# Second graph layer: one gather per tile of edges into 64 slots, with the slot of an item read from a table

## The edit

- A tile of 128 edges is gathered once, into slot (tile modulo 64). The source indices are laid out by tile instead of by item, for which the first stage loads the source list a second time in another layout.
- TensorE and ScalarE find an item's slot at run time: for each group of six a packed word gives the first tile and the offsets of the others.
- ScalarE copies the logit column of each item, one column at a time, into a small tile `raw`, from which VectorE reads it.
- SyncE waits for every four tiles that have landed and passes that on as `landed`; it waits until the items of four slots are done, by a table, and passes that on as `slots_free`, for which GpSimd waits.
- The last groups have three items instead of six.
- The ring and the experts' weights share one tile; both halves of the weights are loaded after the last item.

```diff
@@ -52,6 +52,13 @@
 ITEMS = TW + J - 1
 GW = -(-ITEMS // UW)
 assert GW % SW == 0
+RING = 64
+UT = 4
+TG = -(-TW // UT)
+RG = RING // UT
+ISSUED = 2
+ENDING = [((GW - SW + k) * UW, UW) for k in range(SW - 4)]
+ENDING += [(i, min(UW // 2, ITEMS - i)) for i in range((GW - 4) * UW, ITEMS, UW // 2)]
...
+                pool.memset(tile_i[LAST[0]:LP], 0).then_inc(zeroed, 1)
+                whole, last, rest = LAST
+                tiles = io["src"][0:last * 4 * QW].rearrange("(p k q) -> p k q", k=4, q=QW)
+                act.dma_start(tile_i[0:whole], tiles[0:whole]).then_inc(tile_in, 16)
+                act.wait_ge(zeroed, 1)
+                act.dma_start(tile_i[whole:last], tiles[whole:last]).then_inc(tile_in, 16)
+                act.dma_start(tile_i[last:LP].rearrange("p k q -> p (k q)")[:, 0:rest],
+                              io["src"][last * 4 * QW:E1].unsqueeze(0)).then_inc(tile_in, 16)
...
-                for rows, bank in ((src_rows, parts[1]), (src_lo, parts[2])):
-                    for k in range(I4):
-                        ins = pe.transpose(bank[:, k * 128:(k + 1) * 128], rows[:, k, :], c.ident[:])
+                for k in range(4):
+                    pe.transpose(parts[1][:, k * LP:(k + 1) * LP], tile_rows[:, k, :], c.ident[0:LP, 0:LP])
+                for k in range(I4):
+                    ins = pe.transpose(parts[2][:, k * 128:(k + 1) * 128], src_lo[:, k, :], c.ident[:])
...
@@ -686,6 +704,7 @@
                 link(v.tensor_tensor(below_w[:], spread(last_f[:], 2, [LP, 4, J]), spread(edge_of[:], 1, [LP, 4, J]), ALU.is_lt))
                 v.tensor_reduce(whole[:], below_w.rearrange("p k w -> p w k"), AX_X, ALU.add).then_inc(whole_ready, 1)
                 v.wait_ge(whole_summed, 1)
+                first = tab.first
                 link(v.tensor_tensor(first[:], looked[2][:, 0:J], c.row[:, 0:J], ALU.add))
...
+                v.wait_ge(tile_in, 48)
+                v.tensor_copy(tile_rows[:], tile_i[:])
...
-                v.tensor_copy(tab.src_i[:], parts[1][:])
+                v.tensor_copy(tab.src_i[:, 0:4 * LP].rearrange("q (p k) -> q k p", k=4),
+                              parts[1][:, 0:4 * LP].rearrange("q (k p) -> q k p", p=LP))
...
         self.up_w = K * self.hc * 128
-        self.w1 = m.sb("w1_all", [128, experts, self.up_w + self.hc])
-        self.w2 = m.sb("w2_all", [128, experts, self.hc, D])
+        n1, n2 = experts * (self.up_w + self.hc), experts * self.hc * D
+        self.both = m.sb("w_all", [128, max(n1 + n2, room)])
+        self.w1 = self.both[:, 0:n1].rearrange("p (e f) -> p e f", e=experts)
+        self.w2 = self.both[:, n1:n1 + n2].rearrange("p (e k f) -> p e k f", e=experts, k=self.hc)
...
-        half_ring = lambda w: w[:, 0:SW // 2 * UW * ZF].rearrange("p (s u f) -> p s u f", s=SW // 2, u=UW)
-        rings = (half_ring(c.wts.w1.rearrange("p e f -> p (e f)")), half_ring(c.wts.w2.rearrange("p e k f -> p (e k f)")))
-        ring = lambda s: rings[s // (SW // 2)][:, s % (SW // 2), :, :]
+        ring = c.wts.both[:, 0:RING * ZF].rearrange("p (s f) -> p s f", f=ZF)
...
+        raw = m.sb("raw", [QW, 2, UW])
...
-        size = lambda g: min(UW, ITEMS - g * UW) if isinstance(g, int) else UW
+        LOOPS, EACH = GW // SW - 1, SW * UW
+        tiles_of = lambda tg: min(UT, TW - tg * UT)
...
+        def tiles_from(engine, q):
+            pack = engine.value_load(t_pack_i[0:1, some(q, 1)], min_val=0, max_val=2 ** 24 - 1)
+            return pack, pack & 511
+
+        def tile_of(pack, t0, u):
+            return (t0 + ((pack >> (9 + 3 * (u - 1))) & 7) if u else t0).with_bounds(min_val=0, max_val=TW + UW)
+
+        def row_of(pack, t0, u):
+            slot = (tile_of(pack, t0, u) & (RING - 1)).with_bounds(min_val=0, max_val=RING - 1)
+            return ring[:, bass.ds(slot, 1), :].squeeze(1)
...
-                sp.wait_ge(part_ready, (GW - SW // 2) * UW)
+                sp.wait_ge(free_ready, 1)
+                for tg in range(TG):
+                    ahead = tg + ISSUED
+                    if RG <= ahead < TG:
+                        sp.wait_ge(part_free, sp.value_load(free_i[ahead:ahead + 1, 0:1], min_val=1, max_val=ITEMS + PART))
+                        sp.sem_inc(slots_free, 1)
+                    sp.wait_ge(gathered[tg % RG], 16 * (UT * (tg // RG) + tiles_of(tg)))
+                    sp.sem_inc(landed, 1)
+                sp.wait_ge(part_ready, ITEMS)
                 for e in range(NE1):
                     c.wts.load_up(sp, io, e)
-                sp.wait_ge(part_ready, ITEMS)
-                for e in range(NE1):
                     c.wts.load_down(sp, io, e)
                 sp.wait_ge(router.norm.xl_ready, router.ahead)
...
-                for g in range(GW):
-                    s = g % SW
-                    if g >= SW:
-                        pool.wait_ge(part_free, PART + (g - SW + 1) * UW)
-                    for u in range(size(g)):
-                        at = bass.IndirectOffsetOnAxis(ap=tab.src_i[:, g * UW + u:g * UW + u + 1], axis=0)
-                        pool.indirect_dma_start(ring(s)[:, u, :], None, c.z_table, at).then_inc(gathered[s], 16)
-                    if g == 0:
+                for tg in range(TG):
+                    if tg >= RG:
+                        pool.wait_ge(slots_free, tg - RG + 1)
+                    for u in range(tiles_of(tg)):
+                        t = tg * UT + u
+                        at = bass.IndirectOffsetOnAxis(ap=tab.src_i[:, t:t + 1], axis=0)
+                        pool.indirect_dma_start(ring[:, t % RING, :], None, c.z_table, at).then_inc(gathered[tg % RG], 16)
+                    if tg == 1:
                         pool.partition_all_reduce(most[:, 0:2], c.most_of[:, 0:2], 128, bass.bass_isa.ReduceOp.max).then_inc(most_out, 1)
...
-                        pe.wait_ge(prob_ready, g * UW + (u + 1))
-                        pe.wait_ge(part_free, g * UW + (u + 1))
-                        ins = pe.matmul(part[bank][0:P, 0:D + 1], prob[:, half, u, :], ring(s)[:, u, 0:D + 1], start=True, stop=True)
+                def group(i0, n, half, q, u0, bank0):
+                    pack, t0 = tiles_from(pe, q)
+                    for u in range(n):
+                        pe.wait_ge(prob_ready, i0 + (u + 1))
+                        pe.wait_ge(part_free, i0 + (u + 1))
+                        ins = pe.matmul(part[(bank0 + u) % PART][0:P, 0:D + 1], prob[:, half, u, :], row_of(pack, t0, u0 + u)[:, 0:D + 1],
+                                        start=True, stop=True)
                         ins.then_inc(part_ready, 1)
 
-                with pe.Fori(0, GW // SW - 1) as b:
-                    for s in range(SW):
-                        group(b * SW + s, s, s % 2)
-                for s in range(SW):
-                    group(GW - SW + s, s, s % 2)
+                pe.wait_ge(packs_ready, 1)
+                with pe.Fori(0, LOOPS) as b:
+                    for k in range(SW):
+                        group(b * EACH + k * UW, UW, k % 2, b * SW + k, 0, k * UW)
+                for n, (i0, size) in enumerate(ENDING):
+                    group(i0, size, n % 2, i0 // UW, i0 % UW, i0)
                 pe.wait_ge(part_free, ITEMS + PART)
...
-                def exps(g, half):
+                def exps(g, n, half):
                     act.wait_ge(below_ready, g + 1)
-                    act.activation(ex[:, half, 0:size(g)], below[:, half, 0:size(g)], ACT.Exp).then_inc(ex_ready, 1)
-
-                with act.Fori(0, GW // 2 - 1) as b:
-                    for s in range(2):
-                        exps(b * 2 + s, s)
-                for s in range(2):
-                    exps(GW - 2 + s, s)
+                    act.activation(ex[:, half, 0:n], below[:, half, 0:n], ACT.Exp).then_inc(ex_ready, 1)
+
+                def raws(n, half, q, u0):
+                    pack, t0 = tiles_from(act, q)
+                    last = (tile_of(pack, t0, u0 + n - 1) >> 2) + 1
+                    act.wait_ge(landed, last.with_bounds(min_val=1, max_val=TG + 1))
+                    for u in range(n):
+                        ins = act.copy(raw[:, half, u:u + 1], row_of(pack, t0, u0 + u)[:, D + 1:D + 2])
+                    ins.then_inc(raw_ready, 1)
+
+                act.wait_ge(packs_ready, 1)
+                raws(UW, 0, 0, 0)
+                with act.Fori(0, LOOPS) as b:
+                    for k in range(SW):
+                        exps(b * SW + k, UW, k % 2)
+                        raws(UW, (k + 1) % 2, b * SW + (k + 1), 0)
+                for n, (i0, size) in enumerate(ENDING):
+                    exps(LOOPS * SW + n, size, n % 2)
+                    if n + 1 < len(ENDING):
+                        i0, size = ENDING[n + 1]
+                        raws(size, (n + 1) % 2, i0 // UW, i0 % UW)
                 router.scalar(act, c, (looked, part[0:2]))
...
+                flat = lambda ap: ap.rearrange("o g u -> o (g u)")
+                link(v.memset(t_row[:], 1.0))
```

(142 more changed lines are left out.)

## The program it belongs to

```python
z = h @ W.T                                  # h: 3125 nodes x 256
z_src, z_dst = z[src], z[dst]                # 50000 edges
logits = z_src @ a_src + z_dst @ a_dst + e_feat @ a_e
e = jax.nn.leaky_relu(logits, 0.2)
m = jax.ops.segment_max(e, dst, num_segments=N)
ex = jnp.exp(e - m[dst])
denom = jax.ops.segment_sum(ex, dst, num_segments=N)
alpha = ex / denom[dst]
h_out = jax.ops.segment_sum(alpha[:, None] * z_src, dst, num_segments=N)
...
x = x + _L0_gnn_ref(_layernorm(x), ...)
x = x + _L0_ffn_ref(_layernorm(x)[None], ...)[0]
x = x + _L1_gnn_ref(_layernorm(x), edge_attr_64, L1_gnn_W, L1_gnn_A, src, dst)
x = x + _L1_ffn_ref(_layernorm(x)[None], ...)[0]
```

## Where the time went without the edit

| what | value |
|---|---|
| time of the profiled execution | 1700.02 us |
| its span | 1698.1 us |
| busy: PE, DVE, ACT, POOL | 1256.9, 1237.6, 367.1, 906.6 us |
| gathers of z_table (POOL, L1936) | 415, from 837.3 us |
| addition to the accumulator (DVE, L2056) | 415, mean 426 ns |
| one-hot matrix (DVE, L2043) | 415, mean 399 ns |
| product (PE, L1960) | 830 matmuls for 415 items, mean 508 ns |
| logits, three operations for each group (DVE) | from 906.6 us, about 165 ns each |
| exponential (ACT, L1975) | 70, mean 207 ns |
| first gather of the second experts' rows (POOL, L1645) waited for its indices | 83.6 us |
| loads of the second experts' weights | 16 of 512 KB, median 8.3 us to landing |

### Its profile

One profiled execution on the slowest core, in us unless ns is written; L12 is line 12 of the kernel. 1 busy time (PEld: TensorE's weight loads), 2 busy tenths in 40 slices (PEclk: granted clock), 3 DMA queues, 4 the chain that ended last, 5 costly groups with the idle time before them and its releaser, 6 DMA issues. The chain is left out here.

```text
span 1698.1 us, 29331 instructions
## 1 busy us (share of the span) xinstructions
PE 1256.9 (74%) x8335; PEld 889.0 (52%) x8336; DVE 1237.6 (73%) x2881; ACT 367.1 (22%) x840; POOL 906.6 (53%) x912
## 2 busy tenths in 40 slices
PE   4576678978886899996625676666666687999991
PEld 1475534434443698895423333344444355899991
DVE  8988599899887677777657888766666585444445
ACT  3003300000000344443301111101111032344440
POOL 2000177777772266662277777777777700455550
PEclk9555789989998899998857999877777776999996
DMA  5061121422140244445599444344333542122226
GB/s 147 25 227 59 27 39 32 107 37 34 32 138 4 66 136 136 136 133 190 171 370 269 108 107 107 107 107 107 107 107 106 186 136 76 57 71 68 71 68 242
DMA packets 89450, 188.98 MB, mean 111 GB/s; under 512 B 20982, under 2 KB 45995, under 8 KB 88948
## 3 DMA queue, kind: packets, MB, share of 16 engines
q0 software_dynamic: 39024, 86.98, 19.5%
q1 hardware_dynamic: 50266, 100.59, 18.1%
q10 hardware_dynamic: 68, 0.40, 0.1%
HBM read 156.74 MB, written 31.56 MB: 111 GB/s over the span
## 5 line engine op out<-in xcount | busy, mean ns | idle before, releaser
L1936 POOL DMA_INDIRECT L_ffn_w_all<-z_table,tables_src_i x415 | 399.1, 962 | 180.9 <-issue 123.2
L1960 PE MATMUL windows_part<-L_ffn_w_all,windows_prob 128*125 128x257 f32 x830 | 312.5, 508 | 157.4 <-DVE acc_windows L2056 140.8
L1960 PEld LDWEIGHTS windows_part<-L_ffn_w_all,windows_prob 128*125 128x125 f32 x830 | 178.1, 243 | 291.5 <-issue 264.6
L964 POOL DMA_INDIRECT gat_edges_ring<-h_table,gcn_ids_src_i x256 | 243.5, 951 | 82.3 <-issue 77.7
L995 PE MATMUL gat_edges_ps_sum<-gat_edges_payload,gat_edges_hi_hot 128*125 128x500 f32 x512 | 239.7, 625 | 49.1 <-DVE gat_edges_payload L1078 49.1
L1684 PEld LDWEIGHTS L_ffn_ps_h<-L_ffn_xs_t,L_ffn_w_now 128*128 128x128 f32 x1728 | 209.2, 194 | 16.9 <-issue 6.9
L1684 PE MATMUL L_ffn_ps_h<-L_ffn_xs_t,L_ffn_w_now 128*128 128x128 f32 x1728 | 214.7, 278 | 4.5 <-DVE L_ffn_xs_t L1763 1.8
L1645 POOL DMA_INDIRECT L_ffn_xs<-x_rows,L_ffn_from_i x108 | 121.2, 1122 | 161.7 <-DVE L_ffn_from_i L1247 127.5
L1656 POOL DMA_INDIRECT y_rows<-L_ffn_y,L_ffn_to_i x108 | 127.2, 1178 | 145.0 <-DVE L_ffn_y L1772 145.0
L1694 PE MATMUL L_ffn_ps_y<-L_ffn_w_all,L_ffn_hidden_s 128*128 x864 | 204.1, 380 | 0.0
L2056 DVE TENSOR_TENSOR acc_windows<-windows_part,acc_windows 125x257 f32 x415 | 176.7, 426 | 19.0 <-issue 4.0
(11 more groups left out here) (418 smaller groups left out, 1500.5 us busy)
## 6 DMA issues: line engine op xcount, KB each, us to landing
windows_dst_line<-dst_line_dram SPq DMA_DIRECT2D x24, 576.0 KB, 6.9
gcn_hi_line<-hi_line_dram SPq DMA_DIRECT2D x26, 512.0 KB, 4.4
L_ffn_attr<-in_edge_attr_dram SPq DMA_DIRECT2D x50, 250.0 KB
L_ffn_w_all<-in_L_ffn_W_dram SPq DMA_DIRECT2D x24, 512.0 KB, 8.3
gat_edges_hi_line<-hi_line_dram SPq DMA_DIRECT2D x32, 250.0 KB
L_ffn_w_all<-z_table,tables_src_i POOLq DMA_INDIRECT x415, 2.8
L_ffn_y_back<-y_rows SPq DMA_DIRECT2D x12, 512.0 KB, 8.7
gat_edges_ring<-h_table,gcn_ids_src_i POOLq DMA_INDIRECT x256, 2.4
```

Source lines behind the costliest of these rows:

```text
L964: pool.indirect_dma_start(ring[:, slot, u, :], None, c.h_table, at).then_inc(gathered[slot], 16)
L1936: pool.indirect_dma_start(ring(s)[:, u, :], None, c.z_table, at).then_inc(gathered[s], 16)
L1960: ins = pe.matmul(part[bank][0:P, 0:D + 1], prob[:, half, u, :], ring(s)[:, u, 0:D + 1], start=True, stop=True)
```

## On the chip

Change in run time: -1.1%.

| kernel | median us | lowest to highest | ratio to before, 95% interval |
|---|---|---|---|
| before | 1695.7 | 1687.61 to 1700.37 (11 runs) | |
| with the change | 1674.3 | 1668.9 to 1688.24 (11 runs) | 0.9894 [0.9865, 0.9922] |

The change makes the kernel faster: 21 us by the medians, and 13 to 23 us by the interval of the ratio, which is about 1% and clear of the noise. The forecast was 1670 us (1658 to 1692).

A forecast was written before the change was run, and what follows sets the result against it. The prediction took GpSimd's gathers to bound the second graph layer for most of its length. Its sum was 1696.3 - 29 (24 gathers removed) + 3 (losses) = about 1670 us, range 1658 to 1692 us.

The forecast's parts named there:

- The gain is the gathers: Second graph layer, GpSimd: removing 24 of 415 gathers at 1.22 us each saves 29 us, all on the limiting path.
- The gathers set the end of the layer: Second graph layer: VectorE alone would end at 1293 to 1322 us, so GpSimd's gathers, last near 1333 us, set the end.
- the new table work: VectorE, second graph layer: some 20 short operations, about 4 us, fall where VectorE's lead hides them.
- 0.93 to 1.0 us: VectorE's own time per item in the second graph layer; 386 to 415 us from a start at 906.6 us.
- The tail of 13 to 19 us: Layer's end, behind the last gather: signals via SyncE and ScalarE's copies lengthen it, groups of three shorten it; 1 to 2 us lost.
- ScalarE's copies and run-time addresses: Second graph layer: ScalarE's six copies a group fit beside work keeping it busy 7 us in 50; run-time addresses were the risk.
- The way to lose that the forecast named: TensorE and ScalarE's run-time addresses make a VectorE item 1.17 us; layer ends 1392 us, kernel about 1711 us; chance of slower 0.10.
- Late loads of the weights: Experts, behind the layer: up weights no longer load early, but the first gather's 83.6 us wait for indices should cover them.
- The first stage, 1 us lost: First stage, ahead of the second graph layer: it may lose 1 us.

## Review

### Why the prediction was right in its size and wrong about what sets the end

**The gain is the gathers: right.** The forecast took GpSimd's indirect gathers as the limit of the second graph layer and valued the 24 that fall away at 1.22 us each, 29 us. The main cause of the measured 21 us is this: with 24 of 415 gathers left out of the kernel before, and nothing else done, it took 1667.2 us instead of 1695.48 us and the layer became 30.7 us shorter; with 24 idle gathers added to the changed kernel it took 1698.86 us and all of the gain was gone. Start to start the gathers are 0.95 + 0.30 = 1.25 us apart rather than the forecast's 1.22 us, a small error of counting them in a window of 50 us. The Trainium skill, "Perfetto Trace Analysis", section "GPSIMD Engine Instruction", advises to time GpSimd by the spacing of starts and not by the reported duration; the trace agrees, as 946 ns of duration would have made the 24 gathers 23 us and not 30 us.

**"The gathers set the end of the layer": the step that failed.** That held before the change and was carried over to after it. In the changed kernel VectorE's logits wait 10.9 us for ScalarE's copies of what was gathered, all of it before the first two groups, and then for nothing that arrives; before, they waited 83.7 us for gathers, and with 24 idle gathers added to the changed kernel they wait 35.0 us for the copies. VectorE's own chain sets the end, for two reasons that the forecast lacked. It starts at 922.4 us instead of 906.6 us: the forecast let it start as before and put the new table work into its lead, and the table work indeed cost little (the tables were ready at 911.8 us, 71.2 us after the first gather, where before the logits themselves began 69.3 us after it), but the signal of landed tiles had to pass SyncE, whose queue was issuing other loads until 920 us. And an item costs 1.05 us, (1357.0 - 922.4) / 415, outside the 0.93 to 1.0 us that the forecast gave VectorE: a round of sixty items takes 63.6 to 63.9 us instead of 59.2 to 59.7 us. In part that is the new way of writing its two waits, which made one of them an instruction of its own between one-hot and addition, 0.80 us a step instead of 0.73 us. With the waits written as before the kernel took 1668.24 us, a round 61.5 to 62.2 us, and the layer was 5.2 us shorter; the cause of the rest of the slower round stays open. With SyncE's other loads moved away the layer ended 7.1 us earlier, though the kernel gained nothing, in part because those loads were then awaited behind it. No run had both, and they should not be added up to 12 us: with either one VectorE's logits waited for copies again near the end (9.6 and 4.8 us), so that the gathers had come near to binding.

**The tail of 13 to 19 us: its sign held, its reason did not.** From last gather to last addition it became 19.4 us instead of 14.4 us between the same starts. The forecast blamed the passing on of signals and ScalarE's copies. But in the changed kernel with 24 idle gathers, where these all are and the gathers bind, the tail is 14.7 us. So the 5 us are not the relay's: they are items by which VectorE is behind.

**What was lost in the layer, in numbers.** Against the kernel before with only the gathers left out, the changed one is 8.1 us longer in the layer: 3.7 us in the stretch of the gathers (497.0 against 493.3 us; 2.2 us of it is one gather at 930 us for which GpSimd waited 2.5 us instead of 0.3 us until slots were free, since VectorE began late) and 4.4 us in the tail (19.4 against 15.0 us).

**ScalarE's copies and run-time addresses: right, as far as the waits show, that they are hidden.** ScalarE was busy 11 to 12 us in 50 instead of 5 to 7, and VectorE waited for a copy only at the start, and 3.6 us in all for TensorE's products. The way to lose that the forecast named, 1.17 us an item from addresses, did not come; the item did become slower, in part from the form of VectorE's own waits, in part from what was not found.

**Late loads of the weights: right.** They are now all issued between 1356 and 1374 us, as the layer ends, no engine is shown waiting for one of them, and GpSimd's first gather of expert rows came 65.9 us after the last addition, against 70.2 us before.

**The first stage, 1 us lost: too small a term to judge.** The layer's gathers began 3.3 us later in the changed kernel. But they began 5.8 us later in the run of the kernel before with gathers left out, whose first stage is that of before, so that this lies within what executions differ by.

**Errors that offset each other.** The layer fell about 5 us short of the forecast (22.6 us instead of 27 to 28 us). Behind the layer the changed kernel was about 5.5 us quicker, 316.3 against 321.8 us, which the forecast did not have. The router's scores came 39.4 us after the last addition, against 44.4 us, and TensorE's granted clock was 0.79 in the 45 us behind the layer against 0.66: more of it at 2.4 GHz and less at 1.2 GHz, so that the same 206 matmuls kept it busy 35.3 us instead of 43.0 us. The kernel before with gathers left out shows the old pair (44.4 us, 0.65); the changed one with gathers added lies between (40.9 us, 0.69), and yet is as quick behind the layer as the change (316.2 us). With the 3.3 us by which the layer began later, these make up the 24.8 us between the two profiled spans (22.6 + 5.5 - 3.3). That the total came within 5 us of the forecast is in part luck: a loss and a gain that it did not have. Which part of the change is behind the quicker time after the layer was not tested.

### What to carry to other kernels

A limit that is taken away uncovers the next: before the value of a removed cost is put down in full, the next engine's own line (its start, and its time for one item times the items) is to be redrawn with what the change does to it. A relay of signals through a third engine is as late as whatever stands ahead of it in that engine's program; here 19 us of other issues stood there (901.4 to 920.1 us). And on an engine at its limit, the instructions of its queue count: look at the gap between two operations in the timeline, not only at their durations.

### What the runs showed of the hardware

- Two operations of VectorE of 0.40 and 0.43 us, with the queue's work between them, are spaced by that work: one more wait as an instruction of its own (21 ns in the record) made the step 0.07 us longer, and putting it back onto a register operation took that away, though 0.24 us of idle time then stood ahead of 74 additions.
- The issue of one load by SyncE took 11.85 us while the DMA engines were fully busy (share 1.05 in the stretch from 880 to 930 us). The same load, issued at 1337 us in the kernel with the loads moved (share 0.87 in those 5 us), took 5.22 us.
- At every turn of its loop of sixty items VectorE stood about 3.5 us with nothing to wait for ("issue" ahead of the logits: 3.3 to 3.6 us at the five turns before the change, 3.4 to 3.9 us at the five after it).
- TensorE's granted clock in the stretch from 1230 to 1280 us was 0.74 in the kernel before and 0.83 in the changed one. Which engine binds does not sort it: it was 0.83 as well in the kernel before with gathers left out and in the changed one with gathers added, 0.87 with SyncE's loads moved and 0.93 with the waits written as before.
